# Rotating and splitting layer 1's queries and keys piece by piece straight from PSUM

## The edit

In layer 1 ScalarE no longer evicts the pieces. VectorE's `rotate(p)` reads piece `p` (of 12) from PSUM: a shuffle into `swapped`, the scaled cosine product from PSUM, and the scaled sine product; GpSimd adds the two and forms the rest, each one piece behind the other; ScalarE makes the high part of a piece and then the middle part of the piece before; VectorE's `low(p - 2)` follows `rotate(p)`. The pieces go round four banks (2 to 5), so TensorE may be four pieces ahead of the cosine product. The 64-row piece is worked on as 128 rows. Tile 3's statistics move behind `rotate(3)` and `low(1)`. Layer 0's code is rewritten but keeps its operations and their order.

```diff
--- before.py
+++ after.py
@@ -352,7 +352,7 @@
         S = []
         for L in range(2):
             names = {}
-            for n in ("p_xn p_tr p_hT q_mm q_ev q_free q_roped q_hi q_rest q_mid q_parts v_mm v_ev qr_sw qr_cos "
+            for n in ("p_xn p_tr p_hT q_mm q_cos q_free q_roped q_hi q_rest q_mid q_parts v_mm v_ev qr_sw "
                       "ld mr0 mr1 mx_mm mx_red mc sx ex dg pv vb ac rcs "
                       "o_tr o_hT y_mm y_add f_xn f_tr f_hT hp_hi hp_ready gu_mm sil gmul "
                       "g_hi g_parts sqs ssum d_mm d_add d_t").split():
@@ -607,11 +607,12 @@
                 s, w = S[L], (w0, w1)[L]
                 pe.wait_ge(s["p_hT"], CH * (n + 1))
                 for u in range(QU[L]):
-                    if n >= 1:
-                        pe.wait_ge(s["q_ev" if L else "q_rest"], QU[L] * (n - 1) + u + 1)
+                    piece = QU[L] * n + u
+                    if piece >= 4:
+                        pe.wait_ge(s["q_cos" if L else "q_rest"], piece - 3)
                     rows = KV_HEADS * DK if L and u == 2 else P
                     for k in range(CH):
-                        mm = pe.matmul(ps[0:rows, 2 + u, :], w[:, k, P * u:P * u + rows], hT[:, n % 2, k, :],
+                        mm = pe.matmul(ps[0:rows, 2 + piece % 4, :], w[:, k, P * u:P * u + rows], hT[:, n % 2, k, :],
                                        start=(k == 0), stop=(k == CH - 1))
                     mm.then_inc(s["q_mm"], 1)
 
@@ -848,7 +849,7 @@
                     for what, *which in late_vectors(0):
                         mm = what(*which, 0)
                     mm.then_inc(mod_mm, 1)
-                pe.wait_ge(s["q_ev" if L else "q_rest"], QU[L] * NTILE)
+                pe.wait_ge(s["q_cos" if L else "q_rest"], QU[L] * NTILE)
                 pe.wait_ge(s["v_ev"], 2 * NTILE)
 
                 pe.wait_ge(s["ld"], LOADED)
@@ -937,48 +938,45 @@
             def pieces(L, n):
 
                 s = S[L]
+                v_n = (D, KV_HEADS * DK)[L]
+
+                def high(u):
+
+                    if L:
+                        act.wait_ge(s["q_roped"], QU[L] * n + u + 1)
+                    else:
+                        act.wait_ge(s["q_mm"], QU[L] * n + u + 1)
+                    if n >= 2:
+                        act.wait_ge(s["q_out"][n % 2][u], OUT[u])
+                    if L:
+                        act.activation(qp[(n + L) % 2][u][:, 0, :], qf[(n + L) % 2][:, u, :], ACT.Copy).then_inc(s["q_hi"], 1)
+                    else:
+                        act.activation(qp[n % 2][u][:, 0, :], ps[:, 2 + u, :], ACT.Copy,
+                                       scale=DK ** -0.5 if u < 2 else 1.0).then_inc(s["q_hi"], 1)
+
+                def middle(n, u):
+
+                    act.wait_ge(s["q_rest"], QU[L] * n + u + 1)
+                    act.activation(qp[(n + L) % 2][u][:, 1, :], qf[(n + L) % 2][:, u, :], ACT.Copy).then_inc(s["q_mid"], 1)
+
+                for u in range(QU[L]):
+                    high(u)
+                    if L and u:
+                        middle(n, u - 1)
+                    elif L and n:
+                        middle(n - 1, QU[L] - 1)
+                if L and n == NTILE - 1:
+                    middle(n, QU[L] - 1)
                 if L and n == 0:
                     act.wait_ge(t_done, TERN)
-                v_n = (D, KV_HEADS * DK)[L]
-                for u in range(QU[L]):
-                    rows = KV_HEADS * DK if L and u == 2 else P
-                    act.wait_ge(s["q_mm"], QU[L] * n + u + 1)
-                    scale = DK ** -0.5 if u < 2 else 1.0
-                    if L:
-                        if n >= 2:
-                            act.wait_ge(s["q_parts"], QU[L] * (n - 2) + u + 1)
-                        act.activation(qf[(n + L) % 2][0:rows, u, :], ps[0:rows, 2 + u, :], ACT.Copy,
-                                       scale=scale).then_inc(s["q_ev"], 1)
-                    else:
-                        if n >= 2:
-                            act.wait_ge(s["q_out"][n % 2][u], OUT[u])
-                        act.activation(qp[n % 2][u][:, 0, :], ps[:, 2 + u, :], ACT.Copy,
-                                       scale=scale).then_inc(s["q_hi"], 1)
-                if L:
-
-                    for u in range(QU[L]):
-                        rows = KV_HEADS * DK if u == 2 else P
-                        act.wait_ge(s["q_roped"], QU[L] * n + u + 1)
-                        if n >= 2:
-                            act.wait_ge(s["q_out"][n % 2][u], OUT[u])
-                        act.activation(qp[(n + L) % 2][u][0:rows, 0, :], qf[(n + L) % 2][0:rows, u, :], ACT.Copy).then_inc(s["q_hi"], 1)
-                def middles():
-
-                    for u in range(QU[L]):
-                        rows = KV_HEADS * DK if L and u == 2 else P
-                        act.wait_ge(s["q_rest"], QU[L] * n + u + 1)
-                        act.activation(qp[(n + L) % 2][u][0:rows, 1, :], qf[(n + L) % 2][0:rows, u, :],
-                                       ACT.Copy).then_inc(s["q_mid"], 1)
-
-                if L:
-                    middles()
                 for j in range(2):
                     act.wait_ge(s["v_mm"], 2 * n + j + 1)
                     act.activation(vall[:, KT * n + 2 * j:KT * n + 2 * j + 2, 0:v_n],
                                    ps[:, 6 + j, :].rearrange("p (t d) -> p t d", t=2)[:, :, 0:v_n],
                                    ACT.Copy).then_inc(s["v_ev"], 1)
                 if L == 0:
-                    middles()
+                    for u in range(QU[L]):
+                        middle(n, u)
 
             def exps(L, unit, first=False, last=False):
                 s = S[L]
@@ -1149,42 +1147,44 @@
 
             def split(L, n):
 
-                s = S[L]
-                U = QU[L]
-                rows = [KV_HEADS * DK if L and u == 2 else P for u in range(U)]
-                q, parts = qf[(n + L) % 2], qp[(n + L) % 2]
-                if L:
-
-                    if n == 0:
-                        dve.wait_ge(rope_in, 32)
-                    for u in range(U + 1):
-                        if u < U:
-                            dve.wait_ge(s["q_ev"], U * n + u + 1)
-                            dve.stream_shuffle(swapped[0:rows[u], u, :], q[0:rows[u], u, :],
-                                               [i ^ 1 for i in range(32)]).then_inc(s["qr_sw"], 1)
-                        if u:
-
-                            sw = swapped[0:rows[u - 1], u - 1, :]
-                            dve.wait_ge(s["qr_sw"], U * n + u)
-                            ins = dve.tensor_tensor(sw, sw, rope[0:rows[u - 1], 1, TILE * (n % 2):TILE * (n % 2 + 1)],
-                                                    ALU.mult)
-                    own.step(ins)
-                    for u in range(U):
-                        r = slice(0, rows[u])
-                        dve.wait_ge(s["qr_cos"], U * n + u + 1)
-                        dve.tensor_tensor(q[r, u, :], q[r, u, :], swapped[r, u, :], ALU.add).then_inc(s["q_roped"], 1)
-                    for u in range(U):
-                        r = slice(0, rows[u])
-                        dve.wait_ge(s["q_mid"], U * n + u + 1)
-                        dve.tensor_tensor(parts[u][r, 2, :], q[r, u, :], parts[u][r, 1, :],
-                                          ALU.subtract).then_inc(s["q_parts"], 1)
-                else:
-                    for u in range(U):
-                        dve.wait_ge(s["q_hi"], U * n + u + 1)
-                        if n >= 2:
-                            dve.wait_ge(s["q_parts"], U * (n - 2) + u + 1)
-                        dve.scalar_tensor_tensor(out=q[:, u, :], in0=ps[:, 2 + u, :], scalar=(DK ** -0.5 if u < 2 else 1.0),
-                                                 in1=parts[u][:, 0, :], op0=ALU.mult, op1=ALU.subtract).then_inc(s["q_rest"], 1)
+                s, U = S[L], QU[L]
+                q, parts = qf[n % 2], qp[n % 2]
+                for u in range(U):
+                    dve.wait_ge(s["q_hi"], U * n + u + 1)
+                    if n >= 2:
+                        dve.wait_ge(s["q_parts"], U * (n - 2) + u + 1)
+                    dve.scalar_tensor_tensor(out=q[:, u, :], in0=ps[:, 2 + u, :], scalar=(DK ** -0.5 if u < 2 else 1.0),
+                                             in1=parts[u][:, 0, :], op0=ALU.mult, op1=ALU.subtract).then_inc(s["q_rest"], 1)
+
+            def rotate(p):
+
+                s, U = S[1], QU[1]
+                n, u = p // U, p % U
+                scale, at = DK ** -0.5 if u < 2 else 1.0, slice(TILE * (n % 2), TILE * (n % 2 + 1))
+                q, sw, bank = qf[(n + 1) % 2][:, u, :], swapped[:, p % 3, :], 2 + p % 4
+                if p == 0:
+                    dve.wait_ge(rope_in, 32)
+                    dve.wait_ge(t_done, TERN)
+                dve.wait_ge(s["q_mm"], p + 1)
+                if p >= 3:
+                    dve.wait_ge(s["q_roped"], p - 2)
```

(82 more changed lines are left out.)

## The computation

```python
def apply_rope(t, cos, sin):
    te = t[..., 0::2]
    to = t[..., 1::2]
    oe = te * cos - to * sin
    oo = te * sin + to * cos
    return jnp.stack([oe, oo], axis=-1).reshape(t.shape)
...
q = x @ q_w.T                      # 16 heads of 16
kv = x @ kv_w.T                    # 4 key/value heads of 16
k, v = jnp.split(kv, 2, axis=-1)
...
q = apply_rope(q, cos, sin)
k = apply_rope(k, cos, sin)
...
logits = jnp.einsum('bhqd,bhkd->bhqk', q, k_ctx) / math.sqrt(dk)
```

## Baseline

| what | value |
|---|---|
| time, median of 3 runs | 963.13 us (961.71 to 964.68) |
| profiled execution: its own time / its span | 963.3 us / 961.6 us |
| busy over the span | PE 92%, DVE 78%, ACT 50%, POOL 31% |
| layer 1's tiles 1 to 3, 501 to 548 us: busy of 47 us | DVE 38.2, PE 30.8, POOL 25.3, ACT 20.1 |
| granted clock of TensorE, 540 to 576 us | 0.50 |
| granted clock of TensorE, 580 to 596 us | 1.00 |

### One profiled run, no edit

The page is one execution under the profiler, slowest core; times in us unless marked ns, Lnnn a source line. Parts: engine busy times, 40 slices in busy tenths (PEclk is TensorE's granted clock), DMA queues, the critical chain, the costliest instruction groups (busy, mean ns, idle before and its releaser), DMA issues. The chain is left out here.

```text
span 961.6 us, 17815 instructions
## 1 busy us (share of the span) xinstructions
PE 883.2 (92%) x5086; PEld 459.9 (48%) x5086; DVE 747.5 (78%) x1820; ACT 479.4 (50%) x702; POOL 300.9 (31%) x456
## 2 busy tenths in 40 slices
PE   5998999999999999999999489999999999878995
PEld 3662433333433655655664223443344334656775
DVE  6749898998898266977778799889889874677664
ACT  2540766666666454231144306666666666465542
POOL 1340132112221112765535501222112223144355
PEclk9985999999999799999998659999999999999998
DMA  8397542355310303010012512110111000000001
GB/s 311 90 202 127 67 62 36 40 67 66 49 18 1 105 32 122 1 44 1 0 42 64 113 29 43 44 36 15 37 42 42 1 2 1 1 0 19 5 22 44
DMA packets 44665, 49.12 MB, mean 51 GB/s; under 512 B 8242, under 2 KB 38082, under 8 KB 44354
## 3 DMA queue, kind: packets, MB, share of 16 engines
q1 hardware_dynamic: 44608, 48.41, 23.8%
HBM read 35.66 MB, written 12.33 MB: 50 GB/s over the span
## 5 line engine op out<-in xcount | busy, mean ns | idle before, releaser
L991 ACT ACTIVATE shared<-ps 128x1024 f32<-128x1024 f32 (+3 forms) x384 | 297.6, 811 | 178.7 <-PE ps L683 176.6
L667 PE MATMUL ps<-ks_a,qs_a 96*128 96x512 bf16 (+3 forms) x768 | 234.4, 356 | 22.9 <-ACT vall_a L977 9.8
L1536 POOL TENSOR_SCALAR_AFFINE_SELECT shared<-shared 128x256 f32<-128x256 f32 x256 | 102.7, 408 | 436.0 <-ACT shared L991 432.7
L1206 DVE TENSOR_REDUCE mraw<-ps 128x1 f32<-128x512 f32 (+2 forms) x352 | 227.7, 681 | 14.5 <-PE ps L667 6.4
L683 PE MATMUL ps<-qs_a,ks_a 99*128 99x512 bf16 (+3 forms) x768 | 182.3, 331 | 0.7 <-ACT shared L991 0.4
L667 PEld LDWEIGHTS ps<-ks_a,qs_a 96*128 96x128 bf16 x768 | 69.2, 100 | 200.7 <-DVE mraw L1206 95.4
L701 PE MATMUL ps<-shared,vbuf 128*32 128x512 f32 (+3 forms) x1536 | 164.3, 501 | 0.7
L1203 DVE CUSTOM_DVE_ANT_0 ps<-ps,causal 128x384 f32<-128x384 f32 (+1 forms) x256 | 152.5, 652 | 7.2 <-PE ps L667 5.1
L683 PEld LDWEIGHTS ps<-qs_a,ks_a 99*128 99x128 bf16 x768 | 65.7, 99 | 65.1 <-ACT shared L991 36.5
L782 PE MATMUL ps<-hT,qs_a 128*128 128x512 f32 x192 | 85.2, 592 | 0.0
L786 PE MATMUL ps<-hp,gu1r 128*128 128x512 f32 x256 | 64.2, 404 | 12.4 <-DVE qs_a L1456 12.2
(11 more groups left out here) (166 smaller groups left out, 1095.3 us busy)
## 6 DMA issues: line engine op xcount, KB each, us to landing
qs_a<-q_parts SPq DMA_DIRECT2D x96, 128.0 KB, 3.8
ks_a<-k_parts SPq DMA_DIRECT2D x48, 128.0 KB, 5.6
q_parts<-shared SPq DMA_DIRECT2D x16, 192.0 KB, 2.8
q_parts<-attn_a SPq DMA_DIRECT2D x16, 192.0 KB, 2.8
xres<-in_x SPq DMA_DIRECT2D x4, 512.0 KB, 8.3
ks_a<-in_guT SPq DMA_DIRECT2D x1, 2048.0 KB, 7.4
out<-xres SPq DMA_DIRECT2D x4, 512.0 KB, 3.0
k_parts<-shared SPq DMA_DIRECT2D x4, 384.0 KB, 7.0
```

The lines of the kernel that those rows point to most:

```text
L667: mm = pe.matmul(ps[:, bank, n * j:n * (j + 1)], qs[0:M_ROW, slot, half, h, P * q:P * (q + 1)], ks[0:M_ROW, slot, 0 if L else h, at:at + n ...
L991: act.activation(prob[:, k % RING, 2 * pair:2 * pair + 2, 0:TILE - off], ps[:, 4 + 2 * pair:6 + 2 * pair, 0:TILE - off], ACT.Exp).then_inc ...
L1206: dve.tensor_reduce(mraw[:, int(kind == "tail"), heads[0]:heads[-1] + 1, half * KT + q], ps[:, bank, 0:m * len(heads)].rearrange("p (h k) ...
L1536: pool.affine_select(out=v, in_=v, compare_op=ALU.is_ge, fill=0.0, base=0, pattern=[[0, 2], [1, P]], channel_multiplier=-1).then_inc(s["dg ...
```

## Forecast, written ahead of the run

The ScalarE, VectorE and GpSimd chain over pieces before layer 1's attention was the bound: rotate(4) near 514.0, seven 3.6 us periods plus 2.1 to 541.3, then 5.3 to 546.6 against 548.0, 1.4 us less; 961.8 us, range 958.0 to 966.5.

## Measured

New time over old: 0.9964, so close to no change.

The changed kernel took 960.12 us (median of 20 runs, 958.43 to 962.88) against 963.45 us for the kernel before (20 runs, 961.71 to 966.08). The ratio is 0.9964, 95% interval 0.9956 to 0.9973, so 2.6 to 4.2 us less. The profiled execution has a span of 960.0 us.

A forecast was written before the change was run, and what follows sets the result against it.

The forecast's parts named there:

- The period of a piece: Layer 1's loop over pieces: one period taken as 3.6 us; VectorE's own work per piece put at 2.8 to 3.7.
- a floor of 3.4 from the chain sum, rest and middle part: Layer 1's loop: low(p-2) needs add(p-1), rest(p-2) and middle part, so a period is at least 1.28 + 1.28 + 0.63 and hops.
- An operation beside GpSimd: VectorE's low part in the loop: 0.7 us alone, up to 1.14 beside GpSimd.
- The cost at the start: Before the loop: rotate(3) waits for TensorE's piece 3 (about 505.8), statistics only then, so rotate(4) starts near 514.0.
- The sum: Stage before layer 1's attention: its terms together end at 546.6 against 548.0, 1.4 us less.
- Seven periods of 3.6 and a last rotation of 2.1: Layer 1's loop from rotate(4) near 514.0: these bring the stage to 541.3.
- the drain from there to the last value eviction: After the last rotation: add, two rests, the middle part and the eviction take 5.3 us, ending at 546.6.
- the likeliest case: Whole kernel: 961.8 us; chances given as faster 0.3, same 0.47, slower 0.23.
- Where the gain was said to come from: Before layer 1's attention: ScalarE's evictions and tile-wide steps go; VectorE takes the cosine product, GpSimd the sum.
- The rival: Layer 1's loop: GpSimd and VectorE stretch each other every piece; period 4.1 ends 2 us later, 4.4 4 us; slower 0.23.

## Review

### Why the prediction was right in its range and too small in its gain

**What decides the time.** Between layer 0's last down projection and layer 1's first maxima, TensorE waits for the chain over query and key pieces; measured from the start of that down projection to the first maxima matmul, this took 57.73 us before and 55.21 after, and the kernel went from 963.45 to 960.12 us. The main cause of the gain is that the engines share the work in another way: products straight from PSUM on VectorE, sums on GpSimd, no ScalarE eviction. With these shares (four banks and the 128-row key piece among them), but the old order over whole tiles and the statistics where they were, the stretch took 53.06 us, 4.67 less than before, and the kernel 959.32 us. The four banks were not tried apart from the rest; in the kernel before, TensorE had finished the pieces of tiles 2 and 3 at 518.20 and 530.99 us, 3.5 and 3.8 us before ScalarE began to evict them, so it was not the banks that kept them from VectorE there. Moving tile 3's statistics behind the first rotation then costs 2.9 us in the piecewise order (52.28 us with them first, 55.21 as in the change) and 3.7 in the old order (53.06 and 56.79). The piecewise order, the conspicuous part of the change, is worth 0.8 us with the statistics first (53.06 to 52.28) and 1.6 us with them behind (56.79 to 55.21).

**The period of a piece: near, in part by luck.** The prediction put one piece of the loop at 3.6 us, between a floor of 3.4 from the chain sum, rest and middle part, and VectorE's 3.7 beside a busy GpSimd. The trace has 3.56 over two pieces, one of 2.4 and one of 4.7 us by turns. The reason was only half named. An operation beside GpSimd was priced at up to 1.14 us, a mean of the trace before; the instructions are either 0.68 us, or 1.65 to 1.75 when they start behind a GpSimd operation and wait for its end. With the GpSimd rest cut to 64 of 512 columns, the sine product beside it took 0.80 us, the period was 3.14 and the kernel took 956.67 us: GpSimd's work is on the path. With one more piece of slack for the chain through ScalarE and GpSimd the period fell only to 3.40, so the chain is not what holds it. Nor was it a floor: four of the seven periods in the stretch took 2.4 us. In the program the chain starts behind one rotation and the low part that waits for it stands ahead of the next rotation but one, so the loop closes over two pieces and not over one. What the chain does is decide who comes first: where a middle part is 0.2 us late, the sum starts ahead of the low part, and the low part takes 1.75 us instead of 0.68.

**The cost at the start: right, and it is the largest loss that was measured.** The prediction said that the first rotation of tile 1 would wait for TensorE, with the statistics behind it, and that tile 1's second rotation would start 23.4 us after the down projection did (514.0 against 490.6). It started after 512.88 - 489.55 = 23.33 us, behind a wait of 3.86 us. With the statistics put first that wait is filled and the kernel took 958.47 us.

**The sum: right in sign, too small.** The terms that were mis-sized are the last ones. Seven periods of 3.6 and a last rotation of 2.1 were put at 27.3 us and took 26.6 (512.88 to 539.50). That hides two errors of opposite sign: the periods took 23.8 us and not 25.2, since four of the seven were short, and the last rotation took 2.9, since its sine product was a long one. Then the drain from there to the last value eviction was put at 5.3 us and took 5.0 (to 544.50), and 0.1 came from the start. Together this is 1.1 us: a gain of 1.4 was forecast for the stretch and 2.5 measured. The ratio of 0.9964 (0.9956 to 0.9973) is a gain of 0.27% at least; the likeliest case, 961.8 us against the 963.13 known then, was one of 0.14%. 960.12 lies within the range of 958.0 to 966.5.

**Where the gain was said to come from: half right.** The prediction spoke of ScalarE's evictions and the tile-wide steps together. Of the 4.67 us of the new shares, 1.34 were had in the kernel before by letting tile 3's features stand behind tile 2's evictions in ScalarE's order (stretch 56.39 us, 962.77 us): VectorE had waited 1.46 us for an eviction that stood behind them. Of the other 3.3 us, 0.5 came before tile 1's first shuffle (16.7 us after the start of the down projection instead of 17.3) and 2.8 inside the tiles: 12.14, 12.13 and 12.06 us, against 13.15, 13.13 and 12.85 in that kernel with the features behind. In the kernel before, in tiles 2 and 3, three sine products ran beside three cosine products of GpSimd and took 4.2 us together, where alone they take 2.0. How much of the 2.8 each of these operations holds was not taken apart.

**What stays open.** The timed gain is 3.3 us in the medians and 2.6 to 4.2 by the interval, the stretch accounts for 2.5. The missing 0.1 to 0.8 goes along with the clock that was granted to TensorE outside the stretch. Single profiles differ by 2.6 us ahead of the stretch: the three that reached the down projection first, at 489.5 us, had a mean granted clock of 0.96 over the first 480 us, the other five 0.95. Behind attention's first table load the profile before ran 386.5 us at 0.98, the one after 388.5 us at 0.97. Of whole executions, the kernel after took 958.4 to 961.0 us in the 14 of 20 with a mean granted clock of 0.948, and 962.2 and 962.9 in the two at 0.941. Of 29 executions of the kernel before that were timed beside the other kernels, five at 0.948 took 961.8 to 962.4 us and two at 0.941 took 965.6 and 965.7. At 0.948 the medians are 959.7 and 962.1 us: 2.4 apart, which is the stretch's 2.5. The kernel with only the order undone shows the same mixture: five executions of 961.5 to 961.9 us at 0.946, five of 963.6 to 964.7 at 0.941. That the kernel after got 0.948 in 14 of 20 executions and the kernel before 0.948 or more in 6 of 29 may be an effect of the change or chance; no run separates them, and the mean clock also counts the stretch itself.

**The rival.** A period of 4.1 or more, with GpSimd and VectorE stretching each other in every piece, did not come: the long operations of 1.65 and 1.75 us come in every other piece only.

### What to carry to other kernels

Before interleaving pieces, undo the parts of such a change one by one: here the change of engines gave 4.7 us, the new order 0.8 to 1.6, and a block of small operations that was moved out of a wait took 2.9 to 3.7 back. When a loop is made to start on data that another engine is still producing, keep the independent work in front of it, so that it fills the wait. In a loop where VectorE and GpSimd both read two SBUF operands, cost the pair as taking turns (0.68 and 1.27 us here become 1.65 to 1.75 and up to 1.66), and let VectorE's operations with one PSUM operand run beside GpSimd.

### What the runs showed of the hardware

- A VectorE operation of 128x512 with two SBUF inputs took 0.68 us alone and 1.65 to 1.75 beside a GpSimd operation of 1.15 to 1.27 that had started 0.05 or 0.06 us earlier; a GpSimd operation that started 0.15 us behind such a VectorE one took 1.65 instead of 1.27. A shuffle (0.73) and a product with one PSUM input (0.67) never stretched.
- The changed loop, in which VectorE never stood idle for more than 0.14 us over two pieces, settled into an alternation of 2.4 and 4.7 us per piece, and into even periods of 3.40 when the low part came one piece later: which engine's operation starts first, by 0.05 to 0.15 us, makes a stable pattern that a mean hides.
